# A new order of calls on four engines in a two-layer cross-attention kernel

### What is the reference?

```python
# layer 0, x is 32 x 56 x 256, ctx is 32 x 1500 x 128
memory_proj = ctx @ W_mem.T
attn = softmax(x @ memory_proj.T / sqrt(256))
context = attn @ memory_proj
gate = sigmoid(concat([x, context]) @ W_gate.T + b_gate)
x = rmsnorm(x + gate * context) * norm_w
# layer 1, 16 heads of 64
q = layernorm(x) @ Wq * 64 ** -0.5
k, v = split(ctx @ Wkv)
attn = softmax(where(mask, q @ k.T, lowest))
x = x + tanh(attn_gate) * (attn @ v) @ Wo
x = x + tanh(ff_gate) * gelu(layernorm(x) @ W1) @ W2
```

### What does the change do?

Calls of the same functions with the same arguments stand in another order in the lists of the four engines. The SyncE list, with all transfers, is as it was. Cut to what matters:

```diff
 TensorE, front
             warm_up()
+            filler(4)
             queries0()
-            filler(4)
+            context_T(0, 0)
             scores0(0, 0)
+            scores0(0, 1)
+            any_general()
             context_T(0, 1)
-            context_T(0, 0)
             context_T(1, 1)
-            scores0(0, 1)
+            probs0_T(0, 0)
             context_T(1, 0)
-            probs0_T(0, 0)
-            any_general()
             scores0(0, 2)
 TensorE, fast()
-                score_tile(6)
-                contexts0_T(1)
                 probs_T(3)
+                contexts0_T(1)
+                score_tile(6)
+                probs_T(4)
+                gate_z(1)
+                attend(0)
+                gate_m(1)
                 score_tile(7)
-                gate_z(1)
-                probs_T(4)
-                gate_m(1)
-                attend(0)
...
                 score_tile(12)
                 queries1(1, 0, 0)
-                probs_T(8)
+                score_tile(13)
                 queries1(1, 0, 1)
                 queries1(1, 1, 0)
+                probs_T(8)
                 queries1(1, 1, 1)
                 probs_T(9)
-                score_tile(13)
-                absorb(1, 0)
                 probs_T(10)
                 probs_T(11)
+                absorb(1, 0)
+                probs_T(12)
                 attend(3)
-                probs_T(12)
+                probs_T(13)
                 score_tile(14)
+                score_tile(15)
                 absorb(1, 1)
-                probs_T(13)
                 attend(4)
-                score_tile(15)
...
                 attention_out(1, 0)
+                rows2(0)
                 attention_out(1, 1)
-                rows2(0)
                 attention_out(1, 2)
+                attention_out(1, 3)
                 hidden(0, 0, 0)
-                attention_out(1, 3)
...
+                rows2(1)
                 feed_forward_out(0, 0)
-                rows2(1)
-                feed_forward_out(0, 1)
                 hidden(1, 0, 0)
-                feed_forward_out(0, 2)
                 hidden(1, 0, 1)
                 hidden(1, 1, 0)
                 hidden(1, 1, 1)
+                feed_forward_out(0, 1)
+                feed_forward_out(0, 2)
                 feed_forward_out(0, 3)
 VectorE, front
+            any_attended()
+            find_general()
             queries0_in()
-            any_attended()
             maxima0(0, 0)
+            maxima0(0, 1)
+            general_in()
             context_in(0, 1)
+            probs0_in(0, 0)
             context_in(1, 1)
-            find_general()
-            maxima0(0, 1)
-            probs0_in(0, 0)
-            general_in()
             maxima0(0, 2)
 VectorE, fast(), one of many such places
                 masked(19)
-                reciprocal(18)
+                probs_lo(15)
                 masked(20)
-                normalise(18)
                 reciprocal(19)
-                probs_lo(15)
+                probs_lo(16)
                 masked(21)
-                probs_lo(16)
                 masked(22)
+                reciprocal(20)
                 normalise(19)
+                normalise(20)
+                reciprocal(21)
+                reciprocal(22)
+                probs_lo(17)
+                probs_lo(18)
+                normalise(21)
                 masked(23)
-                probs_lo(17)
-                reciprocal(20)
-                normalise(20)
-                probs_lo(18)
-                reciprocal(21)
-                normalise(21)
 ScalarE, fast()
                 exp_tile(0)
-                gates_tanh()
                 exp_tile(1)
...
-                rms(0)
                 rows_in(1)
-                probs_hi(7)
+                gates_tanh()
                 outputs_in(2)
                 exp_tile(10)
+                probs_hi(7)
+                exp_tile(11)
+                exp_tile(12)
+                exp_tile(13)
                 probs_hi(8)
-                exp_tile(11)
```

More of the change, by code:

```diff
@@ L363, in general_inputs @@
                         stats2(0)
+            context_lo(0)
             stats(0)
@@ L367, in _ @@
             mask_bias(0)
+            context_lo(1)
             norm_scale(0)
             mask_bias(1)
-            context_lo(0)
-            context_lo(1)
+            mask_bias(2)
             values_lo(0)
-            mask_bias(2)
             general = is_general(nc.gpsimd)
@@ L579, in fast @@
                 probs_hi(2)
+                probs_hi(3)
                 exp_tile(5)
-                probs_hi(3)
+                probs_hi(4)
                 exp_tile(6)
                 gate(1)
-                probs_hi(4)
                 outputs_in(0)
                 probs_hi(5)
+                probs_hi(6)
                 squares(1)
-                probs_hi(6)
                 exp_tile(7)
@@ L592, in fast @@
                 exp_tile(9)
-                rms(0)
                 rows_in(1)
-                probs_hi(7)
+                gates_tanh()
                 outputs_in(2)
                 exp_tile(10)
+                probs_hi(7)
+                exp_tile(11)
+                exp_tile(12)
+                exp_tile(13)
                 probs_hi(8)
-                exp_tile(11)
                 queries_in(1, 0)
-                exp_tile(12)
                 queries_in(1, 1)
                 probs_hi(9)
+                probs_hi(10)
+                probs_hi(11)
                 queries_hi(1, 0, 0)
                 queries_hi(1, 0, 1)
-                probs_hi(10)
-                exp_tile(13)
-                probs_hi(11)
+                values_hi(1)
+                probs_hi(12)
+                probs_hi(13)
                 outputs_in(3)
-                probs_hi(12)
                 exp_tile(14)
-                probs_hi(13)
+                exp_tile(15)
                 queries_hi(1, 1, 0)
+                queries_hi(1, 1, 1)
                 outputs_in(4)
-                queries_hi(1, 1, 1)
-                exp_tile(15)
                 outputs_in(5)
@@ L620, in fast @@
                 exp_tile(17)
-                values_hi(1)
+                exp_tile(18)
                 values_in(0, 0)
-                exp_tile(18)
-                exp_tile(19)
                 probs_hi(15)
                 probs_hi(16)
+                exp_tile(19)
                 exp_tile(20)
+                exp_tile(21)
+                exp_tile(22)
                 probs_hi(17)
                 probs_hi(18)
-                values_in(0, 1)
-                exp_tile(21)
                 outputs_in(6)
                 probs_hi(19)
-                exp_tile(22)
                 probs_hi(20)
@@ L637, in fast @@
                 exp_tile(24)
+                rms(0)
                 outputs_in(7)
-                rms(1)
                 probs_hi(21)
+                values_in(0, 1)
+                probs_hi(22)
                 exp_tile(25)
-                probs_hi(22)
-                exp_tile(26)
                 probs_hi(23)
                 outputs_in(8)
+                exp_tile(26)
+                exp_tile(27)
+                rms(1)
                 probs_hi(24)
                 probs_hi(25)
-                exp_tile(27)
                 outputs_in(9)
@@ L665, in _ @@
             exp0(0, 0)
-            context_hi(0)
-            context_in(1, 0)
             exp0(0, 1)
             exp0(0, 2)
+            context_in(1, 0)
+            weights0()
             gate_weights_in()
-            weights0()
+            context_hi(0)
             gate(0)
-            values_hi(0)
             squares(0)
+            context_hi(1)
             rows_in(0)
-            context_hi(1)
             gate_rows_in()
             exp0(1, 0)
+            exp0(1, 1)
             queries_in(0, 0)
-            exp0(1, 1)
             exp0(1, 2)
@@ L685, in _ @@
             queries_hi(0, 1, 0)
+            probs0_in(1, 1)
+            values_hi(0)
             queries_hi(0, 1, 1)
-            probs0_in(1, 1)
             general = is_general(nc.scalar)
@@ L951, in fast @@
                 masked(2)
-                normalise(0)
                 reciprocal(1)
                 masked(3)
+                normalise(0)
+                reciprocal(2)
                 normalise(1)
-                reciprocal(2)
                 normalise(2)
+                reciprocal(3)
                 masked(4)
-                reciprocal(3)
+                normalise(3)
                 probs_lo(0)
                 probs_lo(1)
-                normalise(3)
                 reciprocal(4)
                 contexts0_in()
+                normalise(4)
                 masked(5)
-                normalise(4)
                 contexts0_T_in(1)
+                probs_lo(2)
                 masked(6)
                 reciprocal(5)
-                probs_lo(2)
+                probs_lo(3)
+                probs_lo(4)
+                reciprocal(6)
```

(133 more changed lines are left out.)

### What does the profiler show before the change?

How to read it: one execution, slowest core, us unless ns; L and a number is a source line. 1 busy time by engine, 2 the same in 40 slices (tenths; PEclk the granted TensorE clock), 3 DMA queues, 4 the chain that set the end, 5 groups by cost and what they waited for, 6 DMA issues and landing times.

```text
span 113.3 us, 2386 instructions; the slowest of 8 cores (112.2 to 113.3 us)
## 1 busy us (share of the span) xinstructions
PE 107.4 (95%) x838; PEld 94.4 (83%) x838; DVE 70.1 (62%) x215; ACT 60.3 (53%) x154; POOL 18.6 (16%) x28
## 2 busy tenths in 40 slices
PE   6959999999999999999999999999999999999980
PEld 6945488536998889999989999899999888989980
DVE  0074857268059999999659869999995511510120
ACT  5001931325976568667767878589985236131100
POOL 4000000033999400170000004400000010100000
PEclk9999999999999999999999999999999999999999
DMA  3989999999611817300027000000000000000021
GB/s 97 245 283 278 317 336 306 304 363 336 250 43 12 312 52 231 145 0 0 0 52 324 0 0 3 0 6 0 0 3 0 6 0 0 0 3 0 3 78 32
DMA packets 3482, 12.52 MB, mean 111 GB/s; under 512 B 389, under 2 KB 906, under 8 KB 3082
## 3 DMA queue, kind: packets, MB, share of 16 engines
q1 hardware_dynamic: 3466, 12.32, 33.4%
HBM read 12.06 MB, written 0.26 MB: 109 GB/s over the span
## 4 chain that ended last, share of the span: by engine, by line
PE 89%; DMA 6%; SPq 1%; issue 1%; DVE 0%
PE ps L1294 9%; PE ps L1253 7%; PE ps L1333 6%; PE ps L1366 6%; PE ps L1349 6%; DMA ctxT<-in_ctxt 6%; PE ps L1281 5%; PE ps L1174 5%; PE ps L1202 5%; PE ps L1309 5%; PE ps L1311 4%; PE ps L1310 4%; PE ps L1283 4%; PE ps L1282 4%; PE ps L1267 4%; PE ps L1325 3%
## 5 line engine op out<-in xcount | busy, mean ns | idle before, releaser
L493 ACT ACTIVATE ctxT<-ctxT,cmin 128x375 f32<-128x375 f32 x28 | 17.0, 609 | 5.9 <-DVE cmin L844 5.8
L861 DVE TENSOR_TENSOR pT_lo<-ps,pT_hi 125x384 fp32r<-125x384 f32 x28 | 15.1, 549 | 3.1 <-ACT pT_hi L502 3.0
L844 DVE CUSTOM_DVE_ANT_0 ctxT<-ps,mbias 128x375 f32<-128x375 f32 x28 | 15.1, 540 | 1.2 <-issue 0.9
L502 ACT ACTIVATE pT_hi<-ps 125x384 fp32r<-125x384 f32 x28 | 13.3, 487 | 2.6 <-PE ps L1294 2.5
L1294 PE MATMUL ps<-ident,ctxT 128*125 128x128 f32 x84 | 13.2, 276 | 0.1
L855 DVE TENSOR_SCALAR ctxT<-ctxT,rsum 128x375 f32<-128x375 f32 x28 | 13.0, 466 | 0.3
L1294 PEld LDWEIGHTS ps<-ident,ctxT 128*125 128x125 f32 x84 | 11.9, 187 | 0.7 <-issue 0.3
L1309 PE MATMUL ps<-pT_hi,cn_hi 125*128 125x256 f32 (+1 forms) x36 | 11.6, 323 | 0.1
L1311 PE MATMUL ps<-pT_hi,cn_lo 125*128 125x256 f32 (+1 forms) x36 | 10.8, 300 | 0.0
L1310 PE MATMUL ps<-pT_lo,cn_hi 125*128 125x256 f32 (+1 forms) x36 | 10.8, 300 | 0.0
L1281 PE MATMUL ps<-cT_hi,q_hi 128*128 128x376 f32 x28 | 10.7, 382 | 0.0
(11 more groups left out here) (127 smaller groups left out, 199.2 us busy)
## 6 DMA issues: line engine op xcount, KB each, us to landing
ctxT<-in_ctxt SPq DMA_DIRECT2D x6, 500.0 KB, 10.7
ctx<-in_ctx SPq DMA_DIRECT2D x2, 768.0 KB, 18.9
wq<-in_wq SPq DMA_DIRECT2D x2, 512.0 KB, 15.2
ctxT<-in_w SPq DMA_DIRECT2D x1, 1024.0 KB, 6.6
wo<-in_wo SPq DMA_DIRECT2D x1, 1024.0 KB, 5.8
wq<-in_w SPq DMA_DIRECT2D x1, 1024.0 KB, 6.1
ctx<-in_nat SPq DMA_DIRECT2D x1, 512.0 KB, 10.3
wkT<-in_wkt SPq DMA_DIRECT2D x1, 512.0 KB, 17.1
```

The costliest lines, as they stand in the source:

```text
L493: nc.scalar.activation(v, v, ACT.Exp, bias=cmin[:, n:n + 1], scale=-1.0, accum_out=sums[:, n:n + 1]).then_inc(a_exp, 1)
L844: v.tensor_tensor_reduce(out=sc[:, n % RING, :], in0=ps[:, SB[n % 2], ODD:ODD + CH], in1=mbias[:, b, :], scale=-1.0, scalar=-NEG, op0=ALU. ...
L861: v.tensor_tensor(pT_lo[0:KP, u % 2, :, cols], transposed(n), pT_hi[0:KP, u % 2, :, cols].bitcast(fp32), ALU.subtract).then_inc(v_pT, 1)
```

### What were the times without the change?

| what | before |
|---|---|
| time, median of 3 runs | 114.64 us (114.6 to 115.09) |
| span of the profiled execution, slowest core | 113.3 us |
| span of the 8 cores | 112.2 to 113.3 us |
| TensorE busy, 838 matmuls | 107.4 us (95%) |
| TensorE weight loads busy | 94.4 us (83%) |
| VectorE busy | 70.1 us (62%) |
| ScalarE busy | 60.3 us (53%) |
| GpSimd busy | 18.6 us (16%) |
| chain that ended last, by engine | TensorE 89%, DMA 6% |
| longest transfer on that chain | ctxT from in_ctxt, 6% |

### What was expected?

The prediction took TensorE to bound the kernel. Gaps (0 to -0.5 us), hand-overs (+0.2) and the front (+0.1) summed to about -0.1 us, so no change: 114.5 us, range 113.6 to 115.7 us.

### Did it help?

Run time went up by 2.1%.

| | before | new order |
|---|---|---|
| median | 114.91 us (114.6 to 115.54, 5 runs) | 117.27 us (116.87 to 117.98, 5 runs) |
| ratio, 95% interval | | 1.0209 (1.0172 to 1.0246) |
| spans of the cores, profiled execution | 112.2 to 113.3 us | 113.1 to 116.2 us |
| TensorE busy, slowest core | 107.4 of 113.3 us | 108.3 of 116.2 us |
| chain of waits | TensorE 89%, DMA 6% | TensorE 86%, DMA 6%, VectorE 3% |

The table's spans are those of one profiled execution. A ratio compares fast executions alone, without those in which one die (four cores) ran over 1% longer than the other at a lower clock; the new order's 117.27 us is one of these.

The account below looks back on a forecast made before the run.

Parts of the forecast that it names:

- TensorE bounds the kernel: Whole kernel: TensorE is the limit, busy in 107.4 of 113.3 us, with 89% of the chain of waits.
- all its gaps behind the first transfer: TensorE's chain after the first context transfer: gaps of about half a microsecond, 0.5%, are all a better order can win.
- The front: Start of the kernel: fillers cost nothing, an earlier request for the second transfer 0 to +0.4 us; +0.1 us in the sum.
- the fillers and the second transfer: In the front: fillers move ahead of queries0 for nothing; scores0(0, 1) asks for the second transfer earlier, 0 to +0.4 us.
- Hand-overs between kinds of matmul: TensorE's changes from plain fp32 to split matmuls: about 0.2 us each, same number or one more, 0 to +0.2 us.
- the stretches where VectorE is full: Where VectorE is nearly always busy: spreading reciprocals and normalisations removes small waits, up to -0.5 us, or delivers probabilities late.
- The last 20 us are equal: End of the kernel: matmul follows matmul and row chains keep about the same room before their transposes, so nothing changes.
- The strongest way to a slower kernel: Where VectorE is full: late masks and normalisations hold TensorE 0.2 to 0.4 us several times; with second-transfer wait, 115.8 us.
- no change: Whole kernel: the terms sum to about -0.1 us; the chance of a time within 0.5% was 0.42.

Follow-up runs that it names:

- with a wait of 1.2 us, in the old order: The kernel before, with GpSimd's list and the front of ScalarE's list from the new order: 118.0 and 118.64 us, too few for a ratio.

### Why was the prediction wrong?

The main cause of the 2.1%: two changes in the front (the subtraction stands first in GpSimd's list, and ScalarE makes its input later) let GpSimd's subtraction for `cT_lo` (1.78 us, SBUF to SBUF) run just when VectorE has to multiply 3 weights per partition, `v<-w,rsum`. The multiply then takes 1.55 us instead of 0.23 us on all cores, TensorE waits 1.07 us for what follows from it, and behind that wait the granted clock falls to the 1.2 GHz level on one to three of the 8 cores, which costs such a core some 1.6 us more. With the subtraction moved back by three calls, and all else in the new order, the kernel took 115.1 us beside 115.31 us of the kernel before (ratio 0.9974, 0.9953 to 0.9994). With the multiply done by ScalarE and the subtraction left where it was, it took 114.79 us (0.9943). With the collision left in and five idle matmuls in TensorE's wait, it took 116.25 us beside 115.2 us (1.0105): the delay without the fall of the clock.

Point by point:

- *TensorE bounds the kernel, and all its gaps behind the first transfer add up to half a microsecond.* That TensorE bounds the kernel is right (101.36 us from the transfer to the last matmul). The half microsecond is the difference of two large numbers, one of them from a share rounded to whole percents, and it is too low: the new order removed 0.69 us in one stretch, as below. And a bound on what can be won says nothing of what can be lost; the forecast treated both sides as alike.
- *The front costs 0 to +0.4 us, as only the fillers and the second transfer matter.* This is the step that failed. The sum had +0.1 us for the front. From the landed transfer to the queries of half 0 it was +1.75 us on a core without a fall of the clock (-0.18, +1.24, +0.06, +0.63), and 1.6 us more where the clock fell. The fillers and the second transfer were indeed free. The GpSimd and ScalarE lists of the front, where the cause lay, had no term, and neither had the clock: the prediction asked what TensorE waits for, not what would run beside what.
- *Nothing about the order of `gate_bias(1)`.* Missing. Before, it stood behind the transposes of the normalised rows and covered the time in which ScalarE and VectorE scale them; now it stands ahead of them, and TensorE waits 0.69 us there. That is the +0.63 us. It is not of the collision: the wait is there on all 8 cores in the kernel with the subtraction moved back too, and on none in the kernel before. The move of `gate_bias(1)` was not tried alone.
- *Hand-overs between kinds of matmul, 0 to +0.2 us.* From the queries of half 0 to the values of half 0 the difference is +0.07 us; the traces do not separate the hand-overs from the rest.
- *Up to -0.5 us in the stretches where VectorE is full.* Right in its sign, a little small: from the values of half 0 to those of half 1 the new order takes 21.71 us instead of 22.40, 0.69 us less. In the kernel before, a collision of the same kind lies there. GpSimd's `cn_lo` subtraction and a normalisation meet on all cores (VectorE 0.41 us as a rule, here 1.65 to 1.67 us), and the next masked tile (L844) ends late. On core 4, VectorE and TensorE:

```profile
68.25 1.87 POOL L317 TENSOR_TENSOR cn_lo<-ctx,cn_hi 125x768 fp32r<-125x768 f32 x1 [19.05 <-ACT cn_hi L408]
...
68.65 1.67 DVE L855 TENSOR_SCALAR ctxT<-ctxT,rsum 128x375 f32<-128x375 f32 x1
70.25 0.53 DVE L844 CUSTOM_DVE_ANT_0 ctxT<-ps,mbias 128x375 f32<-128x375 f32 x1
...
69.92 1.03 PE L1333 MATMUL ps<-wo,vT 128*128 128x256 f32 x4
70.93 0.41 PE L1281 MATMUL ps<-cT_hi,q_hi 128*128 128x376 f32 x1
```

  and TensorE of the new order, core 4, at the same two calls:

```profile
72.19 1.02 PE L1333 MATMUL ps<-wo,vT 128*128 128x256 f32 x4
72.86 0.52 PE L1281 MATMUL ps<-cT_hi,q_hi 128*128 128x376 f32 x1
```

  The four matmuls of the output projection are followed after 1.01 us in the kernel before and after 0.67 us in the new order. The six transposes of `probs_T(17)` and `probs_T(18)`, a little later, take 1.04 us up to the next matmul instead of 0.58 us. These two places make 0.80 us; the whole stretch differs by 0.69 us. In the new order the subtraction starts at 61.8 us on this core, ahead of the values of half 0, and no normalisation takes over 0.42 us. So the 0.69 us lie at the collision; no run moved that subtraction alone.
- *The last 20 us are equal.* Right: 20.03 and 20.01 us.
- *The strongest way to a slower kernel: masks and normalisations that come late where VectorE is full, 115.8 us.* The time went to that side, 1.5 us further, and by another mechanism: one wait in the front, not several in the attention stretch.

What the runs together say: without the collision the new order would have gained 0.3% (0.9974), or 0.6% with the multiply on ScalarE (0.9943). The forecast of "no change" had the size of the rest about right, in part by luck: a wait of 0.69 us that it did not name and a gain of 0.69 us that it put at up to 0.5 us nearly cancel.

The Trainium skill has the collision in the page "SBUF — State Buffer", section "Who interferes with whom": VectorE and GpSimd share a pair of SBUF ports, and of a VectorE operation in a mode that uses both ports and a GpSimd operation, the later one is blocked for the whole of the other. The trace agrees: the multiply ended 0.03 us behind the subtraction. The Trainium skill's page "VectorE: DVE Perf Modes", section "Mode 2×_2P", names the `tensor_scalar` from SBUF to SBUF as one that can take both ports, and excludes PSUM sources. The runs agree here too: 1.55 us for `v<-w,rsum`, and an unchanged 0.35 us for the `tensor_scalar` that read PSUM beside the same subtraction.

For the clock, the rows show 8 cores with the same wait of 1.06 or 1.07 us and two of them with a fall. The Trainium skill's page "TensorE: Matmul & The Clock Gate", section "What's actually happening", says that recent activity sets the level and that the observation runs free of the kernel's start. That would fit. Why just those two cores, no run here shows.

### What carries over to other kernels?

Before a GpSimd operation between SBUF tensors is moved, look at what VectorE runs at its new time; a tiny SBUF-to-SBUF `tensor_scalar` can be stretched to the end of the GpSimd operation (0.23 to 1.55 us here). The same subtraction cost nothing beside VectorE work that reads PSUM: a join kept its 0.35 us and a copy its 0.69 us. When TensorE is busy throughout, its clock is part of the price of a new wait: here 1.24 us of delay (1.07 us of it listed as a wait) and 1.62 us of lost clock on the cores where it fell, and with 8 cores one such core sets the time. Five idle matmuls in the wait gave the clock's share back (ratio 1.0209 to 1.0105); removing the wait gave back all (0.9974).

Do not take a busy TensorE for one without pauses. The ends of matmuls in these views are modelled: the kernel before lists TensorE as busy in 22.31 of the 22.40 us between the calls for the values of half 0 and of half 1, and yet 0.80 us of pauses at two places were there to be removed. The time from one start to the next shows them.

### What I had not expected of the hardware

- VectorE's multiply of 128 x 3 elements took 1.55 us beside a GpSimd subtraction of 1.78 us that had begun 0.26 us earlier; a reciprocal of 128 x 1 elements that began 0.06 us behind the start of the same subtraction took its 0.16 us.
- One wait of 1.07 us of an otherwise busy TensorE was followed by a lowered clock for most of 4 us on one to three of 8 cores; with a wait of 1.2 us, in the old order, it was five of 8 in the profiled execution. The wait of 0.69 us that every core of the new order has some 7 to 9 us later was followed by no fall in its trace.
